# A fused attention and mixture-of-experts kernel: first x and small weights loaded first, first keys and queries copied straight to the stacks

**Profile.** One profiled execution on the slowest core, in us unless ns is written; L12 is line 12 of the kernel. 1 busy time (PEld: TensorE's weight loads), 2 busy tenths in 40 slices (PEclk: granted clock), 3 DMA queues, 4 the chain that ended last, 5 costly groups with the idle time before them and its releaser, 6 DMA issues.

```text
span 804.5 us, 13114 instructions
## 1 busy us (share of the span) xinstructions
PE 710.2 (88%) x4086; PEld 449.8 (56%) x4087; DVE 567.2 (70%) x1297; ACT 397.2 (49%) x846; POOL 244.6 (30%) x299
## 2 busy tenths in 40 slices
PE   4579899999999999999999999999787899999920
PEld 3456575555665556466545545554465777777710
DVE  6756679777879978686797878853764765555545
ACT  3225465455656666566665766766522222222203
POOL 6426172440081107002411000010264223333334
PEclk9659899799999999999999999999997999999965
DMA  4854215143015102400511294422422023333253
GB/s 135 233 134 121 66 42 145 41 109 90 1 47 139 54 2 65 94 0 1 148 51 42 63 306 133 129 63 65 120 73 100 26 74 110 107 107 106 86 213 132
DMA packets 45112, 75.94 MB, mean 94 GB/s; under 512 B 5711, under 2 KB 23375, under 8 KB 44879
## 3 DMA queue, kind: packets, MB, share of 16 engines
q1 hardware_dynamic: 37167, 57.29, 26.3%
q0 software_dynamic: 4896, 13.67, 5.0%
q10 hardware_dynamic: 2992, 4.26, 1.5%
HBM read 41.91 MB, written 32.93 MB: 93 GB/s over the span
## 4 chain that ended last, share of the span: by engine, by line
PE 68%; DVE 16%; issue 5%; DMA 4%; ACT 3%; POOL 1%; another core or an unknown queue 1%; ACTq 1%; SPq 0%; DVEq 0%; POOLq 0%
PE banks_ps L1157 15%; PE banks_ps L1098 14%; PE banks_ps L1137 14%; PE banks_ps L1194 7%; DVE mx L1355 5%; PE banks_ps L1228 5%; PE banks_ps L1014 2%; PE banks_ps L1105 2%; DMA q_stack<-m_rows 2%; ACT probs L899 1%; PE banks_ps L1290 1%; PE banks_ps L1216 1%; PE banks_ps L1207 1%; PE banks_ps L1019 1%
## 5 line engine op out<-in xcount | busy, mean ns | idle before, releaser
L1355 DVE TENSOR_REDUCE mx<-banks_ps 128x1 f32<-128x512 f32 (+3 forms) x640 | 347.0, 602 | 96.5 <-PE banks_ps L1098 53.2
L899 ACT ACTIVATE probs<-banks_ps 128x512 f32<-128x512 f32 (+3 forms) x640 | 304.6, 545 | 186.6 <-PE banks_ps L1137 172.4
L1137 PE MATMUL banks_ps<-q_stack,k_stack 98*128 98x512 f32 (+3 forms) x640 | 246.2, 401 | 15.4 <-DMA q_stack<-m_rows 7.1
L1098 PE MATMUL banks_ps<-k_stack,q_stack 96*128 96x512 f32 (+3 forms) x640 | 238.4, 402 | 7.3 <-DMA q_stack<-kq_split 2.8
L1098 PEld LDWEIGHTS banks_ps<-k_stack,q_stack 96*128 96x128 f32 x640 | 125.7, 200 | 82.6 <-DVE mx L1355 36.3
L1137 PEld LDWEIGHTS banks_ps<-q_stack,k_stack 98*128 98x128 f32 x640 | 122.8, 196 | 51.7 <-ACT probs L899 28.8
L748 POOL TENSOR_SCALAR_AFFINE_SELECT probs<-probs 128x512 f32<-128x512 f32 x64 | 41.0, 641 | 335.0 <-ACT probs L899 335.0
L1157 PE MATMUL banks_ps<-probs,v_ones 128*17 128x512 f32 (+3 forms) x1280 | 136.3, 544 | 1.0 <-POOL probs L748 1.0
L805 POOL DMA_INDIRECT token_y<-ys,dest x47 | 45.6, 970 | 78.7 <-DVE ys L1798 75.9
L1157 PEld LDWEIGHTS banks_ps<-probs,v_ones 128*17 128x17 f32 x1280 | 29.8, 98 | 66.3 <-issue 40.1
L1194 PE MATMUL banks_ps<-w_up_sb,xg_t 128*128 x188 | 63.8, 462 | 0.3 <-ACT xg_t L952 0.3
(11 more groups left out here) (188 smaller groups left out, 696.3 us busy)
## 6 DMA issues: line engine op xcount, KB each, us to landing
kq_split<-kq_stage SPq DMA_DIRECT2D x32, 256.0 KB, 3.4
k_stack<-kq_split SPq DMA_DIRECT2D x8, 768.0 KB, 6.7
q_stack<-kq_split SPq DMA_DIRECT2D x32, 192.0 KB, 5.9
xg<-slot_x SPq DMA_DIRECT2D x47, 130.0 KB, 2.1
slot_x<-blank SPq DMA_DIRECT2D x11, 520.0 KB, 7.1
w_up_sb<-w_up SPq DMA_DIRECT2D x16, 352.0 KB
kq_split<-kq_stage SPq DMA_DIRECT2D x32, 128.0 KB, 3.2
x_raw<-xT SPq DMA_DIRECT2D x4, 512.0 KB, 6.6
```

The lines of the kernel that those rows point to most:

```text
L899: nc.scalar.activation(probs[:, s % PROB_BUFS, h, off:CH], score_bank(n)[:, off:CH], ACT.Exp)\
L1098: ins = nc.tensor.matmul(dst[:, at:at + keys], q_stack[0:STACK, u % 4, h, tile * P:(tile + 1) * P], k_stack[0:STACK, pair, kb * CH + k0:kb ...
L1137: nc.tensor.matmul(score_bank(n)[:, off:CH], k_stack[:, 2 * g + h // 2, b * P:(b + 1) * P], q_stack[:, u % 4, h, off:CH], start=True, stop ...
L1355: last = nc.vector.tensor_reduce(mx[:, u % 2, h * TPC + tile, kb:kb + 1], bank_of(bank)[:, at:at + keys], AX.X, ALU.max)
```

**Old kernel.**

- time, median of 3 runs: 798.8 us (795.76 to 801.1)
- profiled execution: time, span: 806.27 us, 804.5 us
- TensorE matmul busy: 710.2 us, 88%
- VectorE busy: 567.2 us, 70%
- ScalarE busy: 397.2 us, 49%
- GpSimd busy: 244.6 us, 30%
- mean granted clock: 0.937
- chain that ended last: PE 68%, DVE 16%, issue 5%, DMA 4%

**Task.**

```python
x = L0_attn_x                                   # [1, 2048, 256] float32
def attention(x, Wq, Wkv_down, Wk_up, Wv_up):   # 16 heads of 16, latent 64
    q = x @ Wq; c_kv = x @ Wkv_down
    k = c_kv @ Wk_up; v = c_kv @ Wv_up
    # rotary embedding on 12 of the 16 dimensions of each head of q and k
    scores = einsum('bhqd,bhkd->bhqk', q, k) / sqrt(16)
    weights = softmax(where(causal, -inf, scores))
    return weights @ v
x = layernorm(x + attention(x))
# 16 experts (SwiGLU, inner size 176), each token goes to its best two; one shared expert of 352
x = layernorm(x + moe(x))
```

**Modification.**

- SyncE first loads x of chunk one in two halves, each with a semaphore of its own, and ScalarE and VectorE split each half by itself. w_down moves to ScalarE's queue, ahead of w_k and w_v. w_q and the rope table go to SyncE, behind a wait for w_k and w_v.
- The first key and the first query piece (heads 0 to 7 of chunk one) are copied by six DMAs each from `kq_stage` to the stacks in place of the four stores, the key load and four query loads. Two of the query copies are issued by ScalarE ahead of its read of the projection ("rope", 0, 6).
- The second two pieces have a staging buffer of their own, laid over a part of `probs`; ScalarE waits for their stores before the steps that write there.
- The latent of chunk two (`("latent", 1, 0)`) and its low split on VectorE come behind the maxima of unit 0.

```diff
--- before.py
+++ after.py
@@ -144,7 +144,7 @@
     if ("latent", 1, 0) in aux_at[-1]:
 
         aux_at[-1].remove(("latent", 1, 0))
-        aux_at[-1].insert(len(projection_jobs(0)), ("latent", 1, 0))
+        aux_at[-1].insert(len(projection_jobs(0)) + 1, ("latent", 1, 0))
 
     q_load_at = {}
     for u in range(4, UNITS):
@@ -256,6 +256,7 @@
         turned = lay("turned", early, 9216, [P, 2, 256])
         roped = lay("roped", early, 9728, [P, 2, 256])
         kq_stage = lay("kq_stage", early, 10240, [P, 2, 2, CH], F32R)
+        second_stage = lay("second_stage", late, 26624, [P, 2, 2, CH], F32R)
         latent = lay("latent", early, 12288, [P, CH], F32R)
         latent_hi = lay("latent_hi", early, 12800, [P, CH], F32R)
 
@@ -349,6 +350,9 @@
 
         w_loaded = [sem(f"w_loaded{n}") for n in range(3)]
         hi_ready = sem("hi_ready")
+        first_x = [sem(f"first_x{kt}") for kt in range(KT)]
+        first_low = sem("first_low")
+        first_stacked = [sem("first_k_stacked"), sem("first_q_stacked")]
         x_loaded = sem("x_loaded")
         rope_loaded = sem("rope_loaded")
         tok_loaded = sem("tok_loaded")
@@ -483,6 +487,20 @@
         def rows_of(b, first, end):
             return out[b * CH + first * P:b * CH + end * P].rearrange("(i p) n -> p i n", p=P), base[:, b * TPC + first:b * TPC + end]
 
+        FIRST_PARTS = {0: ((0, 0), (0, 1), (0, 2), (1, 0), (1, 1), (1, 2)), 1: ((0, 0), (0, 1), (0, 2), (1, 0))}
+        FIRST_BY_ACT = ((1, 1), (1, 2))
+
+        def stack_first(eng, is_q, parts):
+
+            eng.wait_ge(kq_ready, 2 * (is_q + 1))
+            if is_q:
+                eng.wait_ge(zeros_low, 1)
+            for two, copy in parts:
+                src = kq_stage[two * (P // 2):(two + 1) * (P // 2), is_q, copy % 2 if is_q else copy // 2]
+                rows = slice(two * SPLIT + copy * DH, two * SPLIT + (copy + 1) * DH)
+                dst = q_stack[rows, 0:2, two::2, :] if is_q else k_stack[rows, 0:GH, 0:CH]
+                eng.dma_start(dst.bitcast(F32), src.bitcast(F32)).then_inc(first_stacked[is_q], 16)
+
         LAST = GH * first_step[UNITS - 1]
 
         def score_bank(n):
@@ -501,6 +519,9 @@
                 eng.wait_ge(act_read, by_act[job])
             else:
                 eng.wait_ge(dve_read, by_dve[job])
+
+        def stage_of(piece):
+            return second_stage[:, piece - 2] if piece in (2, 3) else kq_stage[:, piece % 2]
 
         def rotate(eng, op, job, link):
 
@@ -521,16 +542,17 @@
 
         @block.sync
         def _(sp):
-            sp.dma_start(w_raw[:, OFF_D:OFF_K].rearrange("p (k n) -> p k n", k=KT),
-                         t["w_down"].rearrange("(k p) n -> p k n", p=P)).then_inc(w_loaded[0], 16)
-            sp.dma_start(x_raw[:], t["xT"][:, 0:CH].rearrange("(k p) n -> p k n", p=P)).then_inc(x_loaded, 16)
+            for kt in range(KT):
+                sp.dma_start(x_raw[:, kt], t["xT"][kt * P:(kt + 1) * P, 0:CH]).then_inc(first_x[kt], 16)
+            sp.wait_ge(w_loaded[1], 32)
+            sp.dma_start(w_raw[:, OFF_Q:OFF_D].rearrange("p (k n) -> p k n", k=KT),
+                         t["w_q"].rearrange("(k p) n -> p k n", p=P)).then_inc(w_loaded[2], 16)
+            sp.dma_start(rope[:], t["rope"][:, :, 0:CH]).then_inc(rope_loaded, 16)
             def load_q(u):
 
                 c, g = divmod(u, UNITS_PER_CHUNK)
                 m, j0 = g // 2, GH * (g % 2)
 
-                if u == 0:
-                    sp.wait_ge(zeros_low, 1)
                 if u == 2:
                     sp.wait_ge(zeros_high, 1)
                 if u >= 4:
@@ -555,23 +577,26 @@
 
                 piece = 4 * c + n
                 m, is_q = n // 2, n % 2
+                if piece < 2:
+                    stack_first(sp, is_q, FIRST_PARTS[is_q])
+                    return
 
                 sp.wait_ge(kq_ready, 2 * (piece + 1))
                 for two in range(2):
                     rows = slice(two * (P // 2), (two + 1) * (P // 2))
                     both = 0 if is_q else 1
                     sp.dma_start(kq_dram[c, n, two, both:both + 2].rearrange("copy p n -> p copy n"),
-                                 kq_stage[rows, piece % 2].bitcast(F32)).then_inc(kq_stored[is_q], 16)
-                    sp.dma_start(kq_dram[c, n, two, 2 - 2 * both], kq_stage[rows, piece % 2, 0].bitcast(F32))\
+                                 stage_of(piece)[rows].bitcast(F32)).then_inc(kq_stored[is_q], 16)
+                    sp.dma_start(kq_dram[c, n, two, 2 - 2 * both], stage_of(piece)[rows, 0].bitcast(F32))\
                       .then_inc(kq_stored[is_q], 16)
                 if is_q:
 
-                    sp.wait_ge(kq_stored[0], 16 * 4 * (piece // 2 + 1))
-                    if piece > 1:
-                        sp.wait_ge(k_stacked, 16 * (piece // 2))
+                    sp.wait_ge(kq_stored[0], 16 * 4 * (piece // 2))
+                    if piece > 3:
+                        sp.wait_ge(k_stacked, 16 * (piece // 2 - 1))
                     sp.dma_start(k_stack[0:STACK, 4 * m:4 * m + 4, c * CH:(c + 1) * CH].bitcast(F32),
                                  kq_dram[c, n - 1].rearrange("two copy (d j) n -> (two copy d) j n", j=GH)).then_inc(k_stacked, 16)
-                    sp.wait_ge(kq_stored[1], 16 * 4 * (piece // 2 + 1))
+                    sp.wait_ge(kq_stored[1], 16 * 4 * (piece // 2))
 
             def load_up(q):
 
@@ -602,9 +627,9 @@
                 for job in aux_at.get(s, ()):
                     if job[0] == "rope" and job[2] % 2:
                         store_piece(job[1], job[2] // 2)
-                        if job[1] == 0 and job[2] % 4 == 3:
-                            load_q(job[2] // 4 * 2)
-                            load_q(job[2] // 4 * 2 + 1)
+                        if job[1] == 0 and job[2] == 7:
+                            load_q(2)
+                            load_q(3)
                         if job[2] == 3 and 0 < job[1] < NCH - 1:
                             load_chunk(job[1] + 1)
                         if job[2] == 7 and job[1] + 1 < NCH:
@@ -682,7 +707,7 @@
                 nc.gpsimd.tensor_tensor(lo, src, hi.bitcast(F32), ALU.subtract).then_inc(done, 1)
 
             def split_x(c):
-                pool.wait_ge(x_loaded, 16 * (c + 1))
+                pool.wait_ge(x_loaded, 16 * c)
 
                 pool.wait_ge(pe_aux, aux_no[("rope", c - 1, 7)])
                 split(x_split[:, 0], x_split[:, 1], x_raw[:], x_ready)
@@ -715,10 +740,12 @@
                     rotate(pool, nc.gpsimd, ("rope", c, n), link)
                 pool.wait_ge(roped_ready, k + 1)
                 piece = k // 2
-                if piece >= 2 and n % 2 == 0:
-                    pool.wait_ge(kq_stored[piece % 2], 16 * 4 * (piece // 2))
+                if piece >= 6 and n % 2 == 0:
+                    pool.wait_ge(kq_stored[piece % 2], 16 * 4 * (piece // 2 - 1))
+                elif piece >= 4 and n % 2 == 0:
+                    pool.wait_ge(first_stacked[piece % 2], 16 * 6)
                 cols = slice(256 * (n % 2), 256 * (n % 2) + 256)
-                split(kq_stage[:, piece % 2, 0, cols], kq_stage[:, piece % 2, 1, cols], roped[:, k % 2], kq_ready)
+                split(stage_of(piece)[:, 0, cols], stage_of(piece)[:, 1, cols], roped[:, k % 2], kq_ready)
 
             def inverse_deviation(c):
                 pool.wait_ge(var_ready, c + 1)
@@ -821,21 +848,21 @@
 
         @block.scalar
         def _(act):
+            act.dma_start(w_raw[:, OFF_D:OFF_K].rearrange("p (k n) -> p k n", k=KT),
+                          t["w_down"].rearrange("(k p) n -> p k n", p=P)).then_inc(w_loaded[0], 16)
             act.dma_start(w_raw[:, OFF_K:OFF_V], t["w_k"]).then_inc(w_loaded[1], 16)
             act.dma_start(w_raw[:, OFF_V:2048], t["w_v"]).then_inc(w_loaded[1], 16)
-            act.dma_start(w_raw[:, OFF_Q:OFF_D].rearrange("p (k n) -> p k n", k=KT),
-                         t["w_q"].rearrange("(k p) n -> p k n", p=P)).then_inc(w_loaded[2], 16)
-            act.dma_start(rope[:], t["rope"][:, :, 0:CH]).then_inc(rope_loaded, 16)
-
-            act.wait_ge(x_loaded, 16)
-            nc.scalar.activation(x_split[:, 0], x_raw[:], ACT.Copy).then_inc(hi_ready, 1)
+
+            for kt in range(KT):
+                act.wait_ge(first_x[kt], 16)
+                nc.scalar.activation(x_split[:, 0, kt], x_raw[:, kt], ACT.Copy).then_inc(hi_ready, 1)
             for n, (lo, hi, full) in enumerate(((OFF_D, OFF_K, 16), (OFF_K, 2048, 32), (OFF_Q, OFF_D, 16))):
                 act.wait_ge(w_loaded[n], full)
                 nc.scalar.activation(w_split[:, 0, lo:hi], w_raw[:, lo:hi], ACT.Copy).then_inc(hi_ready, 1)
 
             def high_of_second_chunk():
 
-                act.wait_ge(x_loaded, 16 * 2)
+                act.wait_ge(x_loaded, 16)
                 act.wait_ge(pe_aux, aux_no[("rope", 0, 7)])
                 act.wait_ge(x_ready, 1)
                 nc.scalar.activation(x_split[:, 0], x_raw[:], ACT.Copy).then_inc(hi_ready, 1)
```

(38 more changed lines are left out.)

**Forecast.** The prologue was taken as bound by a chain of loads, splits and copies, not TensorE; 5 us from direct copies plus 0.5 from loads, about 5.5 us carried to the end, gave 793.0 us, range 787.0 to 799.5.

**Effect.** The kernel now needs 0.74% more time.

The changed kernel takes 805.8 us (median of 22 runs, 799.16 to 810.25) against 799.18 us for the kernel before in the same series: ratio 1.0074, 95% interval 1.005 to 1.0099. It is slower by 4 to 8 us. Ratios and their intervals are taken from the fast runs alone, so they differ a little from the ratio of two medians.

The account below looks back on a forecast made before the run.

Parts of the forecast that it names:

- The step on the gap: Prologue, TensorE's 5.10 us wait on the maxima's transfer: chunk two's latent (2.93 us) and split fit in, worth nothing.
- The step on the direct copies: Prologue, first keys and queries: without the DRAM trip, one 3.2 us flight lands near 31, 5 us before 36.28.
- The step on the loads: Prologue loads: x comes 1 to 1.5 us sooner, w_q is ready only near 12.5; gain counted 0.5 us.
- The clock step: Before the first maxima: TensorE idles about 5 us, clock falls to 0.50 again; if not, a few us more.
- The rival way that I named: Prologue queues: direct copies and second stores delay maxima rows and stacks, costing 15 us: 808 us; chance of slower 0.05.

**Why the prediction was wrong.**

The prediction was 793.0 us (787.0 to 799.5), 5.5 us faster; the kernel came out at 805.8 us, ratio 1.0074, and at 1.0044 in a second series. (798.8 less 5.5 is 793.3; the 0.3 us between has no term.)

**The main cause** is the step that I called free: the latent projection of chunk two was moved behind the maxima of the first unit. This move put alone on the kernel before shifted the first score matmul from 51.49 to 54.42 us and made the kernel slower, from 800.5 to 805.4 us, ratio to the kernel before 1.0050 (1.0012 to 1.0087). With the move alone taken back out of the changed kernel, the first score came at 49.34 us in place of 53.94 and the time was 799.68 us, ratio 0.9981 (0.9949 to 1.0013). Four runs had the late latent (a fifth, with wider targets for the copies, comes below): the changed kernel twice, the kernel before with the late latent alone, and the changed kernel with the trip through DRAM put back. Their first scores came at 53.94, 55.13, 54.42 and 55.34 us, with ratios of 1.0031 to 1.0074. Two had the direct copies and the latent in its old place, one with the new order of loads and one with the old: 49.34 and 49.56 us, 0.9981 and 0.9976.

**The step on the gap failed** in this way. (The gap is TensorE's wait, after the maxima of the first unit, until their rows have been copied into the query stack.) I put 2.93 us of latent matmuls and a split of x into the 5.10 us that the maxima's rows fly, and called it hidden. Three things were left out. First, it is a chain of round trips, not a block: 1.21 us of split on VectorE, which can't start before VectorE has made the maxima's rows, 2.94 us of matmuls at half clock, and three reads on VectorE of 0.70 us. From 46.01 to 52.39 that is 6.4 us. Second, TensorE works in order, and behind the latent stand four projection matmuls that need it and maxima of the second unit that don't, together 2.9 us at half clock before (44.80 to 47.67). Third, this work was already in the gap: of the 5 us of flight only 3.82 us were idle. Together 6.4 and up to 2.9 us stand ahead of a score that needed to wait for 5.10 us at most: with the late latent alone, 9.1 us passed from the start of the split (45.35) to the first score (54.42). In its old place the latent cost nothing, as forecast: TensorE did it from 30.59 to 33.52, while it waited until 36.28 for the first stacks.

**The step on the direct copies failed too.** For the copies from the staging buffer straight to the stacks I took one flight of 3.2 us, that of a store to DRAM, and expected the last copy to land near 31 and the first maxima to start 5 us sooner. It flew 8.51 us and landed at 36.4, so the first maxima started at 36.64, against 36.28 before. The twelve copies write 16 partitions each. Between 25 and 35 us they brought the traffic down to 127 GB/s at a DMA share of 1.09; the stores and loads through DRAM, which move each byte twice, had gone at 241 to 257 GB/s at 0.93 to 1.05. With the same bytes and sources and targets of mostly 64 partitions, the rate was 214 GB/s, the last flight 3.67 us, and the first maxima started at 31.57, which is near what I had forecast for the real copies. (That kernel leaves keys and queries in wrong places; it shows the speed of the copies, and its ratio of 0.9955 is only a hint of what they are worth.) The Trainium skill, "SBUF — State Buffer", section on the DMA port swizzle, has partitions 0 to 15 on 4 of 16 ports and 0 to 63 on 8, and measures 104 and 196 GB/s for them in transfers of 1 MiB. By that rule the narrow copies move fewer bytes a second. The traces agree with the order and roughly with the sizes: 127 GB/s and not 104 for the narrow ones, 214 and not 196 for the wide ones, which is near the 205 that 128 KB in every issue of 0.64 us allows. That it is the ports is the page's reading; the runs show only that the wider target is faster.

**The direct copies did help, by a way I did not name.** With them and the second piece's own staging, and the latent in its place, the transfer of the first maxima flew 2.6 to 2.9 us in place of 5.10 and the first score came 1.9 to 2.2 us earlier. Less traffic stood beside it: from 18 to 62 us the DMA engines moved 5.8 MB in place of 7.4, and from 45 to 50 us their share was 0.62 to 0.68 in place of 1.02. The staging alone doesn't do it: with the trip through DRAM put back and the staging kept, the share was 1.04 and the first two transfers of maxima took 4.6 us in the median. In time the gain is not certain: ratios of 0.9981 and 0.9976, each interval reaching just over 1.

**The step on the loads had the mechanism right and the size wrong.** I counted only 0.5 us for x loading first, since w_q now arrives late. w_k and w_v landed at 6.9 us and not near 5.5, so w_q's split ended at 12.93 and not near 12.5. The latent was read from 12.96 us on, against 12.68 before: 0.3 us lost in place of 0.5 gained. With the direct copies alone and the old loads the ratio was 0.9976, with the new loads 0.9981.

**The clock step held in part.** TensorE idled for 10.6 us ahead of the first maxima, where I had said about 5, and the granted clock fell to 0.50, which is 1.2 GHz, as forecast. The Trainium skill, "TensorE: Matmul & The Clock Gate", section "What's actually happening", has two levels only and activity as what releases the throttle; the trace agrees, with 0.50 and 1.00 and other values only where a stretch holds a change. What I did not price: all that follows in this stretch runs at half clock too. The four projection matmuls behind the latent took 1.22 us at a granted clock of 0.50, and 0.74 us in the one trace that had 1.00 there. The later the first scores, the longer the half clock lasted: to 55 us with the first score at 49.34, to 58 us with it at 51.49 before, to 62 us with it at 54.42.

**The rival way that I named**, direct copies and second stores that crowd the maxima's rows, did not happen: those rows took 3.0 us in the median of the first two transfers, against 5.0 before. The kernel was slower by a way that was not on my list, and that the 808 us of this rival stand near the measured time is luck.

Not settled: how much of the first series' 1.0074 is scatter. In the two traces of the changed kernel there is a lag of 2.5 and 3.6 us at the first score, 1.9 and 3.3 us at GpSimd's first inverse deviation, some steps into chunk two; the intervals of the two series are 4.0 to 7.9 and 0.6 to 6.4 us. So the lag is enough for the second series and explains a part of the first, and a further cost of some us is neither shown nor ruled out. How the lag reaches the end no trace shows: at the last chunk's inverse deviation the changed kernel stands at 585.7 and 586.1 us and the kernel before at 586.3, but that trace is of an execution of 806.27 us, 7 us over its median. That the time is lost rests on the medians and their intervals.

**What to carry to other kernels.**

A wait of an in-order engine is only free for work whose whole chain, with its round trips to other engines and all that stands behind it in the order, ends inside the wait; look first at what the wait already holds, and at what stands behind the new work in the order. Before a trip through DRAM is replaced by direct copies, compare how many partitions each copy writes: take the flight from a copy of that shape, not from a store of another.

**What the runs showed of the hardware.**

- Twelve 128 KB copies within the on-chip memory, each into 16 partitions, moved 127 GB/s with the DMA engines at a share of 1.09; into 64 partitions (two: 32 partitions by two) 214 GB/s at a share of 0.99. The engines count as busy in both, so the DMA share doesn't tell which it is; GB/s beside it does.
- A transfer of 8 KB, the rows of the maxima, flew 5.10 us beside the loads of the second piece and the rope table, and 2.59 us with the same loads begun about 0.7 us earlier and no first stores and loads through DRAM ahead of them.
